# Output stores by 128-channel block from GpSimd's queue, and the first weight block loaded ahead of the second input tile, in a transformer layer with a dense mixture of experts

## The diff under test

In part A the first of four weight blocks is loaded between the first two x tiles instead of after both. In the last half-expert each 128-channel block of the output (256 KB) is stored from GpSimd's queue as soon as it is accumulated; before, each tile of eight blocks (2 MB) was stored from SyncE's queue. The kernel's end waits for both counters.

```diff
-            load_x(0)
-            load_x(1)
-            wqkv_parts = []
-            for i in range(4):
+            wqkv_parts = [None] * 4
+
+            def load_wqkv_part(i):
                 sg.dma(nc.gpsimd,
...
-                wqkv_parts.append(sg.n)
+                wqkv_parts[i] = sg.n
+
+            load_x(0)
+            load_wqkv_part(0)
+            load_x(1)
+            for i in range(1, 4):
+                load_wqkv_part(i)
...
                     ev_acc[(s, t, oc)] = sv.inc(li)
                     bank_r(bk, sv, ev_acc[(s, t, oc)])
+                    if s == 2 * E - 1:
+                        nc.gpsimd.wait_ge(sv.sem, ev_acc[(s, t, oc)])
+                        sg.dma(nc.gpsimd,
+                            AP(outT, t * 512 + oc * 128 * TOK,
+                               [[TOK, 128], [1, 512]]),
+                            AP(acc, t * 4096 + oc * 512,
+                               [[NT * 4096, 128], [1, 512]]))
                 EB_C[("ghfree", t % 2)] = st.n
                 ev_dn_used[s] = st.n
-
-                if s == 2 * E - 1:
-                    nc.sync.wait_ge(sv.sem, ev_acc[(s, t, CCH - 1)])
-                    sy.dma(nc.sync,
-                        AP(outT, t * 512, [[TOK, 128], [128 * TOK, CCH], [1, 512]]),
-                        AP(acc, t * 4096, [[NT * 4096, 128], [512, CCH], [1, 512]]))
...
+        nc.sync.wait_ge(sg.sem, sg.n)
         nc.sync.wait_ge(sy.sem, sy.n)
```

## The program it belongs to

```python
x = x + attn(layernorm(x), W_qkv, W_proj, b_proj)   # linear attention, relu(q), relu(k)
x = x + ffn(layernorm(x), router_w, up_w, down_w)
# ffn: x (4, 4096, 1024), 8 experts, 1024 -> 4096 -> 1024, top 4 of 8
h = gelu(einsum('bsd,edh->bseh', x, up_w))
expert_outputs = einsum('bseh,ehd->bsed', h, down_w)
output = sum over the top 4 of weight * expert_outputs
```

## Baseline

| what | value |
|---|---|
| time, two runs | 4423.93 and 4939.77 us |
| the profiled execution's own time | 4422.21 us |
| its span, core 4 (cores: 4410.8 to 4420.7 us) | 4420.7 us |
| TensorE busy | 4062.1 us (92%) |
| chain that ended last, lines 852 and 890 (up, down) | 40% and 40% |
| last accumulation into `acc` (line 898) ends | 4413.3 us |
| stores of the output: `outT<-acc`, SyncE, 4 of 2048 KB | 6.9 us each, from issue to landing |

### Its profile

The page is one execution under the profiler, slowest core; times in us unless marked ns, Lnnn a source line. Parts: engine busy times, 40 slices in busy tenths (PEclk is TensorE's granted clock), DMA queues, the critical chain, the costliest instruction groups (busy, mean ns, idle before and its releaser), DMA issues.

```text
span 4420.7 us, 48786 instructions; the slowest of 8 cores (4410.8 to 4420.7 us)
## 1 busy us (share of the span) xinstructions
PE 4062.1 (92%) x18335; PEld 1813.4 (41%) x18704; DVE 1114.7 (25%) x2373; ACT 833.4 (19%) x1398; POOL 146.8 (3%) x153
## 2 busy tenths in 40 slices
PE   5995753699999999999999999999999999999989
PEld 2442211244444444444444444444444444444434
DVE  2333455422222222222222222222222222222212
ACT  1331222211111111111111111111111111111111
POOL 0000000000000000000000000000000000000000
PEclk8997876799999999999999999999999999999999
DMA  5131213305050505050505050505050504141421
GB/s 82 26 51 24 48 34 76 48 20 77 20 77 20 77 20 77 20 77 20 77 20 77 20 77 20 77 20 77 20 75 22 73 24 68 28 67 29 67 67 39
DMA packets 264162, 213.54 MB, mean 48 GB/s; under 512 B 3584, under 2 KB 253568, under 8 KB 263936
## 3 DMA queue, kind: packets, MB, share of 16 engines
q0 software_dynamic: 217552, 155.22, 25.2%
q1 hardware_dynamic: 46384, 55.19, 3.8%
HBM read 353.01 MB, written 12.58 MB: 83 GB/s over the span
## 4 chain that ended last, share of the span: by engine, by line
PE 90%; DVE 4%; DMA 2%; issue 2%; ACT 1%; another core or an unknown queue 0%; DVEq 0%; ACTq 0%; SPq 0%; POOLq 0%
PE ps L852 40%; PE ps L890 40%; PE ps L312 5%; PE ps L558 1%; PE ps L618 1%; DMA xf32h<-xT 1%; DMA wqkv<-wqkvT 1%; PE ps L154 1%; DVE qp L521 1%; DMA xbfA<-xT 0%; PE ps L821 0%; PE ps L341 0%; DVE gcmp L686 0%; ACT v L333 0%; DVE y L229 0%
## 5 line engine op out<-in xcount | busy, mean ns | idle before, releaser
L852 PE MATMUL ps<-y,w 128*128 128x512 bf16 x8027 | 1774.1, 380 | 9.4 <-issue 0.5
L890 PE MATMUL ps<-gh,dn_bf 128*128 128x512 bf16 x8028 | 1764.5, 379 | 8.6
L890 PEld LDWEIGHTS ps<-gh,dn_bf 128*128 128x128 bf16 x8192 | 801.6, 98 | 966.5
L852 PEld LDWEIGHTS ps<-y,w 128*128 128x128 bf16 x8192 | 797.3, 98 | 970.0 <-issue 21.2
L862 ACT ACTIVATE gt<-ps 128x512 bf16<-128x512 f32 x1024 | 611.2, 597 | 1159.2 <-PE ps L852 1133.0
L869 DVE TENSOR_TENSOR gh<-gt,ge 128x512 bf16<-128x512 bf16 x1024 | 435.5, 425 | 1400.7 <-ACT gt L862 1400.7
L898 DVE TENSOR_TENSOR acc<-acc,ps 128x512 f32<-128x512 f32 x512 | 351.9, 687 | 1400.7 <-PE ps L890 1359.7
L833 ACT CAST ge<-ps 128x512 bf16<-128x512 f32 x64 | 37.3, 583 | 1723.4 <-PE ps L821 1723.4
L312 PE MATMUL ps<-wqkv,xlnA 128*128 128x512 bf16 x998 | 230.8, 386 | 23.7 <-DMA wqkv<-wqkvT 14.6
L312 PEld LDWEIGHTS ps<-wqkv,xlnA 128*128 128x128 bf16 x1024 | 99.0, 99 | 148.0 <-issue 39.9
L58 POOL DMA_DIRECT2D w<-upw x64 | 55.9, 874 | 2705.4 <-PE ps L852 1953.8
(11 more groups left out here) (86 smaller groups left out, 679.1 us busy)
## 6 DMA issues: line engine op xcount, KB each, us to landing
w<-upw POOLq DMA_DIRECT2D x64, 1024.0 KB, 9.1
dn_bf<-downw POOLq DMA_DIRECT2D x64, 1024.0 KB, 9.4
y<-yscr SPq DMA_DIRECT2D x32, 1024.0 KB, 5.3
xbfA<-xT POOLq DMA_DIRECT2D x8, 1024.0 KB, 9.0
xf32h<-xT SPq DMA_DIRECT2D x16, 512.0 KB, 3.8
outT<-acc SPq DMA_DIRECT2D x4, 2048.0 KB, 6.9
wqkv<-wqkvT POOLq DMA_DIRECT2D x4, 1024.0 KB, 8.8
x_bfB<-xT POOLq DMA_DIRECT2D x4, 1024.0 KB, 10.9
```

Source lines behind the costliest of these rows:

```text
L852: li = nc.tensor.matmul(bk[:, 0:512], up_bf[:, cc * 2048 + hc * 128: cc * 2048 + (hc + 1) * 128], ysrc(cc), start=(cc == 0), stop=(cc == C ...
L890: li = nc.tensor.matmul(bk[:, 0:512], dn_bf[:, hc * 1024 + oc * 128: hc * 1024 + (oc + 1) * 128], gh2[t % 2][:, hc * 512:(hc + 1) * 512], ...
```

## Timing with the edit

New time over old: 0.994, so faster.

The kernel runs at 0.994 of the time before, 95% interval 0.9928 to 0.9952; the medians of all runs are 4405.86 and 4426.5 us. That is 0.6% less, clear of noise, and 4405.86 us is within 6 us of the 4400 us of the prediction. (In some executions one die of the chip, or both, grants a lower clock; the medians of all runs include them, the ratios leave them out, without them the medians are about 4399 and 4424 us, and where such an execution was the profiled one, a core of the other die is shown.) The two profiled executions took 4422.21 and 4397.55 us, 24.7 us apart, and their slowest core is the same one, core 4.

The account below looks back on a forecast made before the run. Matmuls bound the kernel nearly everywhere, except at the middle of the last half-expert. 4422 us, less 21.4 for the gap and slow clock and 1 for the tail, gives about 4400 us, range 4386 to 4424.

Parts of the forecast that it names:

- The main cause: Middle of the last half-expert: y reloads wait behind SyncE's stores, TensorE waits 18.9 us; moving stores to GpSimd removes this.
- The clock behind the gap: After the wait TensorE runs at 0.51 of its clock; about 2.5 us more are lost, and this goes too.
- The tail: After the last accumulation, 7.4 us before; only 256 KB stored last, change -4 to +3 us, taken as -1.
- That little queues up: GpSimd's output stores: 3.0 to 4.0 us each, one ready every 3.5 us, so few wait for the one before.
- The strongest way to the other side: Store period of 5 us or more: 16 stores trail by 24 us, eating the gain, ending at about 4425 us.
- The start gains nothing: First projection waited for its normalised tile at 41.0 us, not weights; the new load order brings no gain.
- third in line: At the start, the weights that the second projection waits for at 47.7 us keep their place in the load order.

## Review

### Why the prediction was right

**The main cause, and it was foreseen: in the last half-expert the reloads of y, the experts' input for the last two tiles, no longer stand behind the output stores in SyncE's queue.** Before, TensorE stood 18.9 us between the second and the third tile: a 6.9 us store, two reloads of 5.3 us each behind it, and 1.4 us for the last accumulation and the steps between, though the tiles to be overwritten had been free for 55 us. With only the reloads put ahead of the stores in the same queue, everything else as before, the kernel took 4401.2 us (one execution) against 4423.8. With only the stores moved to GpSimd's queue, still 2 MB each, it ran at 0.9951 of the time before. The whole change ran at 0.994. So about 22 of the 25 us that the profiled executions differ by come from the order of that queue.

**The clock behind the gap was sized right.** I had said that about 2.5 us are lost at half clock after the wait. Between the gap and the last accumulation the changed kernel gained 2.6 us more, and in the run with small stores still on SyncE, which kept a 15.2 us wait, the first 128 matmuls after it took 30.28 us against 27.73 for the next 128. The loss isn't the same everywhere: over the eight cores of the kernel before, it took 29.8 to 31.0 us from the gate matmul behind the gap to the next gate matmul, against 28.05 us in the changed kernel's core 4, so 1.8 to 3.0 us were lost.

**The tail was priced as a compromise, and came out better in the sum than I took it.** The tail is the time from the end of the last accumulation to the end of the span. I took -1 us out of a range of -4 to +3, because each 256 KB store waits for the one before it and a slow one could leave a queue at the end. It was -2.8 us: 4.6 us against 7.4. Inside it two terms were off, in opposite directions. Of the 4.6 us, GpSimd took 0.6 us to issue the store and the store 2.3 us to land, together 2.9 us, just under the 3 to 4 us that I had given it; but then SyncE stood 1.5 us at the closing barrier, where it had stood 0.2 us in the kernel before, and that I had not counted. In five of the other seven cores the last store waited for the one before it, but by 0.1 us at most, and their tails are 4.9 to 5.0 us.

**That little queues up held at the end, but with less margin than the slowest core shows.** I had estimated 3.0 to 4.0 us from one store to the next, against 3.45 us between two blocks. My only row for a small GpSimd transfer was the kernel's first, 16 KB beside SyncE's loads, with 4.8 us from issue to issue. In the changed kernel's slowest core, stores that wait for each other follow at 2.83 us at best and at 3.55 to 4.00 us behind a slower one; in five other cores mostly at 3.2 us. So the estimate fits, and it leaves a queue little room to catch up: in core 3 the sixteenth store still began 4.2 us after its block was ready. Two things kept such a delay from the end of the kernel, and I had named neither: no block becomes ready for almost 60 us between the two halves, and the reloads, beside which single stores held their queue for up to 6.1 us, run only in the first half. The Trainium skill (DMA: Bandwidth & Descriptors, Anatomy of one DMA) gives 2.0 us plus bytes over 436 GB/s for a transfer from GpSimd, an estimate of 2.6 us for 256 KB; the trace agrees, with 2.3 us from instruction to landing for most stores of cores 1, 4 and 6, and 2.6 to 2.7 us in the other five.

**The strongest way to the other side did not come about.** It needed a store period of 5 us or more over 16 stores. Single stores reached it, but never more than three in a row took over 4 us, with 4.2 to 4.8 us in core 5. In the slowest core, core 4, one store held the queue for 5.0 us, the one beside the reloads of y, and the queue made up for it within three stores. In that core 7 of the 32 stores waited for the one before them, and the last of all didn't.

**The start gains nothing, as foreseen, though a row moves.** Loading the first weight block ahead of the second x tile alone gave a ratio of 1.0 (0.9982 to 1.0017). The first projection waits for its normalised tile, at 40.9 us after the change as at 41.0 before, not for weights. The second waits for the second weight block, which the prediction calls third in line; in both orders two x tiles and the first block go ahead of it, and it landed at 49.1 us instead of 47.6. What I hadn't foreseen is that the last weight-bound group came 1.8 us later in the changed kernel's trace. Here is the chain of waits before, then after:

```profile
70.36 1.04 PE ps L341 x8
71.39 3.50 PE ps L154 x8
74.89 1.73 PE ps L158 x8
76.62 5.50 PE ps L312 x25
```

```profile
72.13 0.63 PE ps L341 x8
72.75 1.82 PE ps L154 x8
74.57 1.73 PE ps L158 x8
76.30 5.50 PE ps L312 x25
```

TensorE started 1.8 us later and was 0.3 us ahead at 76 us, because eight small matmuls ran in 1.82 us instead of 3.50, and the eight before them in 0.63 instead of 1.04. The granted clock was 0.50 from 71.3 to 73 us before and 1.00 after. Whether the new load order did that or the moment at which the clock happened to rise isn't settled: with the load order alone changed, the same eight took 3.22 us.

**What is shown and what is argued.** That the queue's order is the cause of the gap, and that the load order gives nothing that can be measured, is shown by runs that changed each alone (with the reloads put ahead, one comparable run and its trace, in which TensorE doesn't wait). The tail's share (2.8 us) is read from the traces: the same small stores issued from SyncE had a tail of 2.8 us, and 2 MB stores from GpSimd one of 8.7 us. These differences are too small for the intervals of the timed runs.

### What to carry to other kernels

A queue runs in program order, waits included: a store that has to wait for the last result of a phase holds back every load written behind it, even one whose buffer is long free. Look in the chain of waits for a store followed by loads that an idle engine waits for, and issue the loads at the point where their buffer comes free, or put the stores on another queue. To size such a gap, add the half-clock stretch behind it (here 1.8 to 3.0 us); and before cutting a store into pieces, compare the pieces' period back to back with the interval at which they become ready, in every core and with the other transfers of that stretch running. What still queues matters only if it reaches the last piece.

### What the runs showed of the hardware that was not expected

A store issued from GpSimd had a longer tail than the same store from SyncE, at both sizes, from the end of the last accumulation to the end of the span: 8.7 against 7.4 and 7.3 us for 2 MB, 4.6 against 2.8 us for 256 KB. The end of the chain of waits shows the first part of the difference. In the kernel after:

```profile
4391.50 0.48 issue
4391.98 0.56 POOLq L80
```

And with the 2 MB stores on GpSimd:

```profile
4391.60 0.48 issue
4392.09 0.91 POOLq L80
```

Half a microsecond passes before GpSimd begins the transfer's instruction, where SyncE's chains have 0.04 us; and its 2 MB store then took 7.5 us to land against 6.9. The second part is at the closing barrier. SyncE's waits at the end of the kernel after (what, waited for, us in total, times, longest us):

```profile
SPq L80 <- PEq L80: 1.5, 1, 1.5
```

It was 0.2 us in the kernel before, and 0.4 us with 2 MB stores on GpSimd. PE's queue is named, but its last matmul had ended 5 us before; which engine came late there stays open. All eight cores show these waits, and with 256 KB stores on SyncE it was 0.2 us again. By these numbers small stores from SyncE with the reloads ahead of them should have both the closed gap and the 2.8 us tail; that was not tried.

Some small stores landed late together with a transfer that the program doesn't issue. Apart from the store beside the reloads, four stores of core 4 took 3.0 to 3.5 us to land instead of 2.3, and while each of these four ran, and no other of that core, the profile has a transfer of kind "instruction" on queue 8. For the store of 4273.74 us, the landing time and the row of the DMA queues in the window 4273.5 to 4277.7 us:

```profile
DMA to landing us min/median/max: 3.4/3.4/3.4
q8 instruction: 1, 0.02, 2.0%
```

In core 3 it was four stores with 3.9 to 4.7 us instead of 2.6. In other cores the two mostly, but not always, go together. No run took that transfer away, so that it is the cause is not shown.
